# Graph attention: three matmuls of 129 columns into one accumulator in place of 258 and 129 into two

## The diff under test

The product of `hi` with 258 columns becomes two matmuls of 129 columns with the same weights, and the second one goes to the same columns of PSUM as the first. The second accumulator, VectorE's adds of it and their semaphore are gone; ScalarE's copy now gives the signal that the add gave.

```diff
-                    nc.tensor.matmul(ps[:, i, 0:2 * D], hi, gs[:, jb, :], start=(jb == 0), stop=False)
+                    nc.tensor.matmul(ps[:, i, 0:D], hi, gs[:, jb, 0:D], start=(jb == 0), stop=False)
+                    nc.tensor.matmul(ps[:, i, 0:D], hi, gs[:, jb, D:2 * D], start=False, stop=False)
                     if jb == TINY_BLOCK:
                         nc.tensor.matmul(ps[:, i, 0:D], tiny[:, :], mean_rows[:, :], start=False, stop=False)
                     last = nc.tensor.matmul(ps[:, i, 0:D], lo, gs[:, jb, 0:D], start=False, stop=(jb == T - 1))
...
-                    nc.scalar.copy(acc[:, b:b + HB, :], ps[:, b:b + HB, 0:D]).then_inc(hi_copied, 1)
+                    nc.scalar.copy(acc[:, b:b + HB, :], ps[:, b:b + HB, 0:D]).then_inc(acc_ready, 1)
...
-                    nc.scalar.copy(acc[:, b, :], ps[:, b, 0:D]).then_inc(hi_copied, 1)
+                    nc.scalar.copy(acc[:, b, :], ps[:, b, 0:D]).then_inc(acc_ready, 1)
...
-            def add_low(s):
-
-                for half in range(2):
-
-                    dve.wait_ge(hi_copied, s * 2 + (half + 1))
-                    b = slice(half * HB, (half + 1) * HB)
-                    nc.vector.tensor_tensor(acc[:, b, :], acc[:, b, :], ps[:, b, D:2 * D], ALU.add).then_inc(acc_ready, 1)
-
             with dve.Fori(1, S) as s:
                 for jb in range(T):
                     weights(s, jb, False)
-                    if jb == ADD_AT:
-                        add_low(s - 1)
-                    if jb == ADD_AT + 1:
+                    if jb == RECIP_AT:
 
                         dve.wait_ge(acc_ready, s * 2)
                         nc.vector.reciprocal(rt[:, :], acc[:, :, F]).then_inc(rt_ready, 1)
...
-                    dve.wait_ge(hi_copied, (S - 1) * 2 + k + 1)
-                    nc.vector.tensor_tensor(acc[:, b, :], acc[:, b, :], ps[:, b, D:2 * D],
-                                            ALU.add).then_inc(acc_ready, 1)
                     dve.wait_ge(acc_ready, (S - 1) * 2 + k + 1)
```

More of the change, by code:

```diff
@@ L71, in gat_kernel @@
     EARLY = 4
-    COPY_AT, ELU_AT, ADD_AT, OUT_AT = 5, (9, 11, 13, 15), 2, 20
+    COPY_AT, ELU_AT, RECIP_AT, OUT_AT = 5, (9, 11, 13, 15), 3, 20
     TINY = 2.0 ** -76
@@ L213, in gat_kernel @@
         acc_done = sem("acc_done")
-        hi_copied = sem("hi_copied")
         acc_ready = sem("acc_ready")
```

## What the kernel has to compute

```python
h  = relu(layernorm(x)) @ W
e  = leaky_relu((h @ a1)[:, None] + (h @ a2)[None, :], 0.2)
attention = softmax(where(adj > 0, e, -9e15), axis=1)
out = x + elu(attention @ h)
```

## Where the time went without the edit

| What | Value |
|---|---|
| Median of the timed runs | 220.57 us |
| The profiled execution, its span | 221.06 us, 219.3 us |
| TensorE matmuls busy, count | 204.2 us (93%), 2215 |
| TensorE weight loads busy, count | 178.4 us (81%), 2215 |
| VectorE busy | 199.6 us (91%) |
| ScalarE busy | 169.5 us (77%) |
| Mean granted TensorE clock | 0.979 |
| Weights on VectorE, one source tile | 1.327 us |
| Weight load, the recorded mean | 98 ns |
| Adds in PSUM on VectorE in the stages, and idle ahead of them | 4.2 us, 4.9 us |
| DMA, 40 to 180 us | 365 to 420 GB/s |

### Profiler output for the unedited kernel

How to read it: one execution, slowest core, us unless ns; L and a number is a source line. 1 busy time by engine, 2 the same in 40 slices (tenths; PEclk the granted TensorE clock), 3 DMA queues, 4 the chain that set the end, 5 groups by cost and what they waited for, 6 DMA issues and landing times.

```text
span 219.3 us, 6188 instructions
## 1 busy us (share of the span) xinstructions
PE 204.2 (93%) x2215; PEld 178.4 (81%) x2215; DVE 199.6 (91%) x301; ACT 169.5 (77%) x275; POOL 24.4 (11%) x44
## 2 busy tenths in 40 slices
PE   6599969999999899999999999999999999999990
PEld 6488759888886789999877899998868999989680
DVE  2939899999999989999999699999996999999974
ACT  2349999999998199999881699998834999985042
POOL 1447011000000000004100000013000000050023
PEclk9859999999999999999999999999999999999997
DMA  6999999999999999999999999999999998011002
GB/s 161 372 418 422 415 419 421 422 418 417 421 416 418 415 412 391 385 345 392 383 419 418 368 332 395 343 360 401 406 412 420 291 413 321 0 51 45 0 1 100
DMA packets 20497, 73.25 MB, mean 334 GB/s; under 512 B 2420, under 2 KB 2688, under 8 KB 20352
## 3 DMA queue, kind: packets, MB, share of 16 engines
q1 hardware_dynamic: 19440, 69.74, 81.7%
q0 software_dynamic: 608, 3.16, 3.5%
q10 hardware_dynamic: 432, 0.13, 0.2%
HBM read 70.91 MB, written 2.11 MB: 333 GB/s over the span
## 4 chain that ended last, share of the span: by engine, by line
ACT 40%; PE 28%; issue 15%; DVE 11%; DMA 2%; POOL 1%; ACTq 0%; SPq 0%; DVEq 0%
ACT mask L561 25%; PE ps L430 15%; PE ps L433 9%; DVE w L819 7%; ACT gs L546 5%; ACT en L634 3%; ACT acc L636 3%; DMA xs<-in_x 2%; PE ps L398 2%; PE ps L432 2%; ACT hs L536 1%; ACT w L529 1%; PE ps L369 1%; POOL w L323 1%; DVE res L904 1%
## 5 line engine op out<-in xcount | busy, mean ns | idle before, releaser
L430 PE MATMUL ps<-gs,w 128*128 128x258 f16 x1024 | 176.5, 273 | 4.2 <-DVE gs L826 2.6
L433 PE MATMUL ps<-gs,w 128*128 128x129 f16 x1024 | 173.8, 220 | 0.0
L819 DVE SCALAR_TENSOR_TENSOR w<-cp,cqp,mask 128x1024 f32<-128x1024 bf16 (+1 forms) x124 | 158.0, 1327 | 1.0 <-ACT mask L561 0.6
L561 ACT ACTIVATE mask<-ring 128x1024 bf16<-128x1024 int32 x124 | 124.2, 1049 | 4.3 <-DVE w L819 2.4
L430 PEld LDWEIGHTS ps<-gs,w 128*128 128x128 f16 x1024 | 99.9, 98 | 21.0 <-DVE gs L826 6.2
L433 PEld LDWEIGHTS ps<-gs,w 128*128 128x128 f16 x1024 | 99.9, 98 | 2.1
L336 POOL TENSOR_TENSOR res<-en,xs 128x1024 f32<-128x1024 f32 x3 | 7.1, 2364 | 149.5 <-DVEq L879 149.5
L621 ACT COPY acc<-ps 128x516 f32<-128x516 f32 x6 | 3.5, 590 | 19.2 <-PE ps L433 19.2
L546 ACT ACTIVATE gs<-hs,vf 128x129 f16<-128x129 f32 x32 | 12.3, 392 | 0.0
L398 PE MATMUL ps<-ww,w 128*128 128x130 f32 x64 | 10.5, 317 | 1.0 <-ACT w L529 0.9
L323 POOL TENSOR_SCALAR w<-xs,rstd,shift 128x128 f32<-128x128 f32 x22 | 10.1, 472 | 10.3 <-DVE shift L716 9.1
(11 more groups left out here) (78 smaller groups left out, 76.4 us busy)
## 6 DMA issues: line engine op xcount, KB each, us to landing
ring<-in_adjT SPq DMA_DIRECT2D x128, 512.0 KB, 10.3
xs<-in_x SPq DMA_DIRECT2D x3, 512.0 KB, 6.4
cp<-c_scratch POOLq DMA_DIRECT2D x1, 1536.0 KB, 10.3
out<-res POOLq DMA_DIRECT2D x3, 512.0 KB, 7.6
xs<-in_x SPq DMA_DIRECT2D x2, 256.0 KB, 3.6
out<-res SPq DMA_DIRECT2D x2, 256.0 KB, 2.0
wT_sb<-in_wT ACTq DMA_DIRECT2D x1, 64.0 KB, 4.3
ww<-in_W ACTq DMA_DIRECT2D x1, 64.0 KB, 5.6
```

The costliest lines, as they stand in the source:

```text
L430: nc.tensor.matmul(ps[:, i, 0:2 * D], hi, gs[:, jb, :], start=(jb == 0), stop=False)
L433: last = nc.tensor.matmul(ps[:, i, 0:D], lo, gs[:, jb, 0:D], start=False, stop=(jb == T - 1))
L561: nc.scalar.activation(mask[:, jb % MR, :], ring[:, jb % R, :], ACT.Relu, scale=LIFT).then_inc(mask_ready, 1)
L819: nc.vector.scalar_tensor_tensor(w[:, jb % WR, :], cp[:, bass.ds(s * SC, SC)], cqp[:, jb, 1:2], mask[:, jb % MR, :], ALU.max, ALU.min).the ...
```

## Timing with the edit

The edit cost 1.1% of the run time.

The kernel takes 223.27 us after the change (median of four runs, 223.12 to 223.39) against 220.43 us before: a ratio of 1.0112, with a 95% interval of 1.0086 to 1.0139. The profiled execution has a span of 221.5 us.

What follows compares the result with a forecast made beforehand. The prediction took TensorE to bound the kernel: 220.6 us + 1 for the third matmul - 1.8 for removed waits - 0.5 at the end = 219.3 us, leaned down to 219.0 us, with a range of 217.2 to 223.5.

Steps and rivals of the forecast that it cites:

- What bounds it: Steady stretch: TensorE bounds the kernel without pauses until 213.5 us; eight blocks take 1.33 us, no less than VectorE's 1.33 us.
- Three narrow matmuls at 0.165 to 0.171 us, +1 us: TensorE's blocks: three narrow matmuls against 0.167 us before, -2 to +4 us over 1,024 blocks, taken as +1 us.
- The gain of 2.3 us: TensorE's weight loads no longer wait for VectorE's sum or the weights it delays: 1.8 us of the 2.3 taken.
- TensorE's waits for the sum (0.8 us) and for late weights (1.5 us): Weight loads on the path waiting for VectorE's sum, 0.8 us, and for weights made late by it, up to 1.5 us.
- the 0.5 us at the end: After the last ScalarE copy: without VectorE's add, which ran from 214.27 to 214.69, the tail starts about 0.5 us sooner.
- Weight loads that can't hide: Consecutive loads not hiding behind 129 columns: 0.01 us showing per block adds 10 us, about 229 us; slower overall had 0.22.

## Afterwards

### Why the prediction was wrong

**The main cause.** The forecast was 219.0 us, faster than before; the kernel took 223.27 us against 220.43 us, inside the stated range but slower. The change made each block longer on TensorE, the engine that sets the pace: 173.3 ns in place of 166.8 ns in the steady stretch, so that each of the last three stages took 46.66 us in place of 45.66 us. About half of the longer block is the price of a third matmul as such, and the other half the price of moving between two places in the operand:

| Kernel | Time against the kernel before it was measured with | A stage |
|---|---|---|
| No adds, the wide matmul kept | 0.9861 | 44.98 us |
| No adds, three matmuls that all read the same 129 columns | 1.0003 | 45.84 us |
| No adds, three matmuls, one of which reads the other 129 columns (the change) | 1.0112 | 46.66 us |

From the first kernel to the second a stage grows by 0.86 us over 256 blocks, 3.4 ns each, and from the second to the third by 0.82 us, 3.2 ns each. So the removed adds were worth 1.4%, the third matmul took that back within the noise (the second ratio's interval is 0.9978 to 1.0027), and the steps between the two halves of the row put 1.1% on top. The three stages add up to the loss: each saves 0.68 us of waits and pays 1.68 us in its blocks, 3.0 us in all, against the measured 2.84 us.

**What bounds it: right.** TensorE was said to have no pauses in the steady stretch. After the change its weight loads wait 0.9 us in all from 40 to 212 us, for the operand of the first stage, and its blocks alone make the stages. But not all 1,024 blocks counted, as the prediction had it: the first stage stayed at 50.80 and 50.97 us, because VectorE paces most of it: there it makes the weights (L819) and a low part of `gs` (L826) for each source tile. Its timeline in the kernel after:

```profile
49.69 1.27 DVE L819 SCALAR_TENSOR_TENSOR w<-cp,cqp,mask 128x1024 f32<-128x1024 f32 x1
50.88 0.35 DVE L826 SCALAR_TENSOR_TENSOR gs<-hs,vf,gs 128x129 f16<-128x129 f32 x1
51.15 1.28 DVE L819 SCALAR_TENSOR_TENSOR w<-cp,cqp,mask 128x1024 f32<-128x1024 f32 x1
```

One source tile takes it 1.46 us, before the change as after it, against eight blocks of 0.173 us or 1.39 us on TensorE; ScalarE's masks stand 1.24 us apart.

**Three narrow matmuls at 0.165 to 0.171 us, +1 us: this step failed.** Three took 0.1733 us. The wide matmul's 258 columns and the narrow one's 129 had stood 110.5 and 57.0 ns apart from the next one. So 129 columns more had cost 53.5 ns, at the granted clock of 1.00, and by this estimate some 3.5 ns of each matmul don't depend on its columns. The rounded timeline gave me 0.055 us for the narrow one, which hid that: three matmuls pay it three times and not twice. Each matmul here comes with a weight load, and no run tells which of the two the 3.5 ns belong to. With all three reading the same columns the block came to 170.0 ns, inside my bounds; the other 3.3 ns I didn't foresee. In place of +1 us this term, mis-sized, is 6.5 ns x 768 blocks, +5.0 us.

The Trainium skill ("TensorE: Matmul & The Clock Gate", section "Back-to-back issue gap") gives N / 2.4 + 2.5 ns for the gap of an isolated matmul of N columns at the full clock. By its N / 2.4 the columns alone are an estimated 107.5 and 53.75 ns; the trace here is near the rule, with 3.0 ns in place of 2.5 ns at 258 columns and 3.3 ns at 129.

**The gain of 2.3 us: nearly right, and then gone.** Without the adds and with the wide matmul kept the kernel took 217.48 us against 220.36 us, 2.9 us less. TensorE's waits for the sum (0.8 us) and for late weights (1.5 us) had been the right rows: three stages fell by 0.68 us each, 2.0 us where 1.8 us had been taken. Of the 0.5 us at the end only 0.15 us came. In the changed kernel the last reciprocal does start 0.04 us behind the last copy, where it had been 0.59 us, but 0.4 us of that was given back between VectorE's last sum and the end of the span (2.48 us before, 2.88 us after); why stays open. What remains of the 2.9 us isn't shown to be a gain of the removal: it lies ahead of the stages, where TensorE's first stage began at 25.4 us in that kernel's trace and at 26.4 us in the trace of the kernel before, at mean granted clocks of 0.989 and 0.979. What the prediction missed is that gain and cost aren't independent. With the wide matmul split but all adds left in place, the wait for late weights vanished by itself, and the kernel took 222.68 us, as good as the 223.27 us of the whole change: once TensorE needs 173 ns for a block, VectorE has time for the adds. Taking them away then saves only the wait for the sum, 0.6 us over three stages, and blocks that all go to one accumulator took that back with 1.0 ns each (173.9 in place of 172.9 ns).

**Weight loads that can't hide: the wrong way to slower.** The prediction's strongest way to slower was an extra load that shows behind 129 columns, for about 229 us. It didn't happen. With three loads for a block, each recorded with 98 ns, and one operand for all, matmuls of 129 columns stood 56 to 57 ns apart, like the one that followed a narrow matmul before the change.

The same section of the Trainium skill gives about 81 ns for a matmul of 128 columns in a steady stream of load and matmul. The runs here don't agree: 57 ns with a load for each of 3,072 matmuls, and the measurement decides.

**What was not the cause.** Low parts that start at a multiple of 4 bytes gave 222.33 us, about 0.31 us for a stage, a small part of the loss. The order of the products (222.60 us), which half of the weights is loaded twice (223.40 us) and which part lies first in the row (223.23 us) changed nothing that can be told from noise, and with two accumulators as before the change the 60 ns were there as well. What in the chip makes the first matmul that moves up in the row 4 ns longer stays open; the runs show only where it lies. Not every move up costs this: by a whole row, at the start of the next source tile, it made the distance 58.8 ns in place of 56.5 ns where all three matmuls read the lower half, but left it at 55.9 ns with the low part first in the row and at 56.4 ns with all starts at a multiple of 4 bytes (means over 156 such moves in each trace).

### What to carry to other kernels

Where TensorE sets the pace, count matmuls as well as columns: each, with its weight load, costs some 3 ns of its own here, so a split that keeps the columns still costs, 256 times for a stage. Take such a price from the mean over some twenty blocks, not from single rows that are rounded to 0.01 us, because at 1,000 blocks one nanosecond is one microsecond. And measure a removal together with what replaces it: the wait of 1.5 us for late weights was no gain any more once TensorE had become slower than VectorE.

### What the hardware showed that was not expected

A 129-column matmul took 60 to 61 ns in place of 56 to 57 ns when it was the first to read the upper half of its operand's row behind one that had read the lower half; this held in eight arrangements of weights, order, alignment and accumulator, and it was gone when all three read the same columns. An operand that starts at an odd fp16 element cost about 1.2 ns for a block of three with one accumulator. And weight loads with a record of 98 ns hid behind 129 columns, one after another, but for some 3 ns at most: the matmuls stood 56 to 57 ns apart.
